# A prelude rebuilt: x products first, scores as rows, half of the adjacency turned inside the attention

### What is the reference?

```python
def setup_inputs(seed=0):                # x (2048, 512), adj (2048, 2048) of 0.0 and 1.0 with its diagonal 1.0
    ...                                  # W (8, 512, 64), a1, a2 (8, 64), pairs (10000, 2), Wq, Wk (512, 512)

def _L0_gnn_ref(x, adj, W, a1, a2, W1, b1, W2, b2, W3, b3, W4, b4):
    Wh = jnp.einsum('nf,hfd->hnd', x, W)
    e_src = jnp.einsum('hnd,hd->hn', Wh, a1)
    e_dst = jnp.einsum('hnd,hd->hn', Wh, a2)
    e = jax.nn.leaky_relu(e_src[:, :, None] + e_dst[:, None, :], 0.2)
    e = jnp.where(adj[None] > 0, e, -9e15)
    att = jax.nn.softmax(e, axis=-1)
    h = jax.nn.elu(jnp.einsum('hnm,hmd->hnd', att, Wh))
    enc = jnp.transpose(h, (1, 0, 2)).reshape(x.shape[0], -1)
    out = jax.nn.relu(enc @ W1.T + b1)
    out = jax.nn.relu(out @ W2.T + b2)
    out = jax.nn.relu(out @ W3.T + b3)
    return out @ W4.T + b4

x = _layernorm(x + _L0_gnn_ref(x, adj, ...))
# _L1_gnn_ref: q, k = x[sub] @ Wq.T + bq, x[obj] @ Wk.T + bk per pair; their scores are scattered into a
# sparse 2048 x 2048 attention, softmax over it and the mean of 8 heads; times x
x = _layernorm(x + _L1_gnn_ref(x, adj, pairs, Wq, bq, Wk, bk))
```

### What does the change do?

x and the vectors a1, a2 are loaded from ScalarE's queue at the start, and x products wait for W alone, not for `Wa`. The scores are formed with `Wa` as the stationary operand, so that they come out as rows; `Wa` is made by four wide VectorE instructions in place of sixteen, and the row extremes are taken block by block. The broadcast of the pair keys moves ahead of the small loads and of most x tiles in SyncE's queue. The weights of the network are transposed between x tiles. Adjacency tiles 0 to 7 are still transposed beside x tiles 8 to 15; tiles 8 to 15 are transposed in units 0 and 1, one after each eight matmuls, and Wk and Wq in units 2 and 3. The first block of rows is stored and loaded ahead of the other three; U is scaled head by head in units 1 to 3. Denominators go through SyncE's queue instead of ScalarE's. The result of a unit is divided one unit later, as before, but unit 0 is now written out by itself (no dummy unit ahead, no `bank_set`).

```diff
-            for u in range(2):
-                sp.dma_start(x_in[u], a["x"][u * P:(u + 1) * P, :]).then_inc(x_in_s[u], 16)
+            sp.wait_ge(pair_step, 3)
+            sp.dma_start(f_dram, f_row).then_inc(f_out, 16)
...
+            sp.wait_ge(f_out, 16)
+            for q in range(4):
+                part = slice(q * ET // 4 * P, (q + 1) * ET // 4 * P)
+                sp.dma_start(pair_rows[:, part], f_dram.rearrange("t e -> (t e)")[part].partition_broadcast(P)
+                             ).then_inc(f_in[q], 16)
+                if q < 2:
+                    load_x(q + 2)
...
+            for i in range(4, NT):
+                load_x(i)
...
+                if i in (6, 7):
+                    load_adj(i - 6)
+                if i == 8:
+                    sp.dma_start(Wkr, a["Wk"].rearrange("(o p) n -> p o n", p=P)).then_inc(wqk_in, 16)
+                if i >= 9:
+                    load_adj(i - 7)
+            for i in (9, 10, 11):
+                load_adj(i)
+
...
+            sp.wait_ge(r_ready, 1)
+            sp.dma_start(r_view[:, 0, :], s_rows[:, 0, :]).then_inc(r_out, 16)
+            sp.wait_ge(r_out, 16)
...
+                load_r(0, u)
+            sp.wait_ge(r_ready, 2)
+            sp.dma_start(r_view[:, 1:NB, :], s_rows[:, 1:NB, :]).then_inc(r_out, 16)
+            load_adj(12)
...
+            sp.wait_ge(r_out, 32)
+            load_adj(13)
+            load_r(1, 0)
+            load_adj(14)
+            load_r(1, 1)
+            for m in range(1, NB * H // 2):
+                compact_denominators(m - 1)
+                if m == 1:
+                    load_adj(15)
+                if m == 2:
+                    sp.wait_ge(adj_cast, NT)
+                    sp.dma_start(Wqr, a["Wq"].rearrange("(o p) n -> p o n", p=P)).then_inc(wqk_in, 16)
+                spread_reciprocals(m - 1)
...
             def x_transposed(i):
...
+                pe.wait_ge(x_in_s[i % 2], i // 2 * 16 + 16)
+                if i >= 2:
+                    pe.wait_ge(xT_sb, i - 1)
+                for k in range(KT):
+                    last = tr(ps[:, 2 + i % 2, k * P:(k + 1) * P], x_in[i % 2][:, k * P:(k + 1) * P], ident[:, :])
+                last.then_inc(xT_ps, 1)
...
             def x_products(i):
...
+                pe.wait_ge(xT_sb, i + 1)
...
+                for k in range(KT):
+                    last = mm(ps[:, 4 + i % 2, :], xT[i % 2][:, k * P:(k + 1) * P], W_in[:, k, :], start=(k == 0),
+                              stop=(k == KT - 1))
+                last.then_inc(wh_ps, 1)
+
+            def e_products(i):
+                if i == 0:
+                    pe.wait_ge(wa_ready, 2)
+                if i >= 8 and i % 4 == 0:
+                    pe.wait_ge(e_sb, i // 4 - 1)
+                for k in range(KT):
+                    last = mm(ps[0:40, 6 + i // 4 % 2, i % 4 * P:(i % 4 + 1) * P], Wa[:, k, :], xT[i % 2][:, k * P:(k + 1) * P],
+                              start=(k == 0), stop=(k == KT - 1))
+                last.then_inc(e_ps, 1)
+
+            def adj_transposed(i):
...
+                elif i > NT // 2:
+                    pe.wait_ge(adj_sb1, NT // 2 + 2 * (i - NT // 2 - 1))
+                elif i == 0:
+                    pe.wait_ge(wt_sb, WB)
+                else:
...
+                    pe.wait_ge(adj_sb1, i)
                 for half in range(2):
...
-            with pe.Fori(0, NT // 4) as i_:
-                x_transposed(i_ * 2)
-                x_products(i_ * 2)
...
+            pe.wait_ge(wh_in, 16 * KT)
+            x_transposed(0)
+            x_transposed(1)
+            x_products(0)
+            x_products(1)
+            x_transposed(2)
+            x_transposed(3)
+            e_products(0)
+            e_products(1)
+            for i in range(2, NT):
+                x_products(i)
+                e_products(i)
+                if i + 2 < NT:
+                    x_transposed(i + 2)
+                if i - 2 < WB:
+                    w_transposed(i - 2)
+                if i >= NT // 2:
+                    adj_transposed(i - NT // 2)
+
+            pe.wait_ge(limit_step, 2)
+            for t in range(NT):
+                last = tr(ps[:, 6, t * H:(t + 1) * H], d_rows[:, t // 4, t % 4 * P:(t % 4 + 1) * P], ident[32:32 + H, 32:32 + H])
+            last.then_inc(limit_step, 1)
+
+            def weights_transposed(step):
+                first = 4 * WB + 16 * (1 - step)
+                pe.wait_ge(wqk_in, 16 * (step + 1))
+                if step:
+                    pe.wait_ge(wqk_sb, 4)
+                else:
+                    pe.wait_ge(adj_sb1, NT // 2 + NT)
                 for k in range(16):
-                    last = tr(ps[:, 2 + k // 4, (k % 4) * P:(k % 4 + 1) * P], chunks[first + k], ident[:, :])
+                    last = tr(ps[:, 4 + k // 4, (k % 4) * P:(k % 4 + 1) * P], chunks[first + k], ident[:, :])
                 last.then_inc(wqk_ps, 1)
-                for i in range(*((NT // 2 + 1, 3 * NT // 4 + 1) if first > 4 * WB else (3 * NT // 4 + 1, NT))):
-                    adj_transposed(i - i % 2, i % 2)
-                pe.wait_ge(wqk_sb, 4 if first > 4 * WB else 8)
-
-
...
-            for k in range(8):
-                last = mm(ps[:, 2 + k // 4, (k % 4) * P:(k % 4 + 1) * P], ones[:, :], ones[:, :], start=True, stop=True)
-            last.then_inc(bank_set, 1)
...
+            for m in range(NB):
...
+                for u in range(2):
+                    pe.wait_ge(us_ready, 2 * u + 2)
+                    for j in range(NT):
+                        pe.wait_ge(P_ready, (2 * m + u) * NT + j + 1)
+                        mm(ps[:, 2 * (m % 2) + u, :], Us[u][:, j, :], Pw[j % NP_BUF], start=(j == 0),
+                           stop=(j == NT - 1)).then_inc(P_free, 1)
+                        if m < 2 and j % 8 == 7:
+                            adj_transposed(NT // 2 + 4 * m + 2 * u + j // 8)
+                        elif m >= 2 and (u, j) == (1, 7):
+                            weights_transposed(m - 2)
+            with pe.Fori(1, H // 2) as hp:
                 with pe.Fori(0, NB // 2) as b2:
                     for v in range(2):
                         m = hp * NB + b2 * 2 + v
-                        pe.wait_ge(att_ev, m * 2 + 1)
+                        pe.wait_ge(att_ev, m * 2 - 2)
...
+            x_copy(0)
+            x_copy(1)
+            for i in range(NT):
+                if i == NT - 1:
+                    e_copy(3)
+                wh_copy(i)
+                if i + 2 < NT:
+                    x_copy(i + 2)
+                if i % 4 == 3 and i < NT - 1:
+                    e_copy(i // 4)
+                if 0 <= i - 2 < WB:
+                    w_copy(i - 2)
+                if i == NT // 2 - 1:
+                    adj_cast_and_sum(0)
+                    act.wait_ge(idx_ready, 1)
+                if i >= NT // 2:
+                    if i < NT - 1:
+                        adj_cast_and_sum(i - NT // 2 + 1)
+                    adj_half(i - NT // 2)
...
+            act.wait_ge(limit_step, 1)
+            fn(s_rows[:, 0, :], s_rows[:, 0, :], ACT.Exp, scale=0.8).then_inc(r_ready, 1)
+            adj_cast_and_sum(8)
+            act.wait_ge(limit_step, 3)
+            fn(ED[:, :, :].rearrange("p t h -> p (t h)"), ps[:, 6, 0:NT * H], ACT.Exp).then_inc(ed_ready, 1)
+            fn(q_col[:, :, :].rearrange("p t h -> p (t h)"), ps[:, 6, 0:NT * H], ACT.Exp, scale=-0.8).then_inc(ed_ready, 1)
+            act.wait_ge(ed_ready, 2)
+            sums_spread(0, 0)
+            act.wait_ge(rest_arg, 1)
+            fn(s_rows[:, 1:NB, :], s_rows[:, 1:NB, :], ACT.Exp, scale=0.8).then_inc(r_ready, 1)
+            sums_spread(0, 1)
+            adj_cast_and_sum(9)
...
+            for i in range(12, 14):
+                adj_both(i)
+                adj_cast_and_sum(i + 2)
+            elu_exp(0)
+            adj_both(14)
+            denominators(1, 1)
+            adj_both(15)
+            elu_exp(1)
+            weights_kept(0)
+            denominators(2, 0)
+            elu_exp(2)
+            weights_kept(1)
+            act.wait_ge(u_ready, H - 2)
+            with act.Fori(1, H // 2) as hp:
...
-                    own_step(v.tensor_tensor(wa_tmp, W_in[:, k, :], a_in[w], ALU.mult))
-                    v.tensor_reduce(Wa[:, k, w * H:(w + 1) * H], wa_tmp.rearrange("p (h d) -> p h d", h=H),
-                                    AX.X, ALU.add).then_inc(wa_ready, 1)
-                    dve.wait_ge(wa_ready, 2 * k + w + 1)
+            dve.wait_ge(wh_in, 16 * KT)
+            dve.wait_ge(att_in, 32)
+            for w in range(2):
+                own_step(v.tensor_tensor(wa_tmp[w], W_in, a_in[w].unsqueeze(1).broadcast_to([P, KT, F]), ALU.mult))
+                v.tensor_reduce(Wa[:, :, 32 * w:32 * w + H], wa_tmp[w].rearrange("p k (h d) -> p k h d", h=H),
+                                AX.X, ALU.add).then_inc(wa_ready, 1)
 
...
+            def adj_copies(i):
+                diagonal(i)
```

(277 more changed lines are left out.)

190 lines of the change are left out of this document (67 added, 123 removed).

### What did one profiled run look like?

One profiled execution on the slowest core, in us unless ns is written; L12 is line 12 of the kernel. 1 busy time (PEld: TensorE's weight loads), 2 busy tenths in 40 slices (PEclk: granted clock), 3 DMA queues, 4 the chain that ended last, 5 costly groups with the idle time before them and its releaser, 6 DMA issues.

```text
span 1195.9 us, 14191 instructions
## 1 busy us (share of the span) xinstructions
PE 1081.6 (90%) x3685; PEld 521.2 (44%) x3709; DVE 859.2 (72%) x1496; ACT 319.4 (27%) x526; POOL 630.6 (53%) x580
## 2 busy tenths in 40 slices
PE   3999579999999999999999799989899998968991
PEld 2556444444444444444444344444344443544440
DVE  4821669999999999999964855556777775147776
ACT  1256550011001100200137633331111112042442
POOL 0022334444688888788006777006777777147750
PEclk9999679999999999999999999999899999977996
DMA  8665401111101111111022023326788887357763
GB/s 239 230 238 208 163 25 41 30 27 27 27 27 36 27 27 27 27 37 35 18 79 72 10 89 109 116 106 183 247 265 256 273 267 227 131 185 204 209 176 141
DMA packets 74832, 145.42 MB, mean 122 GB/s; under 512 B 27575, under 2 KB 28804, under 8 KB 72230
## 3 DMA queue, kind: packets, MB, share of 16 engines
q1 hardware_dynamic: 38150, 77.43, 19.3%
q0 software_dynamic: 29408, 63.08, 18.2%
q10 hardware_dynamic: 7232, 4.40, 1.3%
HBM read 127.52 MB, written 17.33 MB: 121 GB/s over the span
## 4 chain that ended last, share of the span: by engine, by line
PE 73%; POOL 10%; DVE 6%; issue 5%; ACT 3%; DMA 1%; SPq 0%; DVEq 0%; ACTq 0%; POOLq 0%
PE ps L702 37%; PE ps L759 9%; POOL arena L572 7%; PE ps L907 6%; PE ps L633 5%; PE ps L782 4%; POOL arena L579 4%; PE ps L710 2%; PE ps L742 2%; PE ps L635 1%; PE ps L649 1%; ACT arena L949 1%; PE ps L894 1%; DVE adjT L1578 1%; DVE stats L1582 1%
## 5 line engine op out<-in xcount | busy, mean ns | idle before, releaser
L702 PE MATMUL ps<-arena 128*128 128x512 f32 x1024 | 441.8, 595 | 1.6 <-DVE arena L1302 1.6
L1302 DVE SCALAR_TENSOR_TENSOR arena<-arena,q_col,adjT 128x512 f32<-128x512 f32 x512 | 372.5, 749 | 39.1 <-PE ps L702 4.1
L702 PEld LDWEIGHTS ps<-arena 128*128 128x128 f32 x1024 | 195.5, 191 | 247.4 <-issue 159.4
L541 POOL DMA_INDIRECT t_dram<-eid,tidx x80 | 90.6, 1132 | 214.0 <-DMA t_dram<-eid,tidx 151.3
L782 PE MATMUL ps<-U,adjT 128*128 128x512 bf16 x492 | 150.4, 385 | 5.5 <-ACT adjT L1134 4.0
L572 POOL DMA_INDIRECT arena<-k_dram,srt x94 | 92.4, 983 | 87.0 <-DMA k_dram<-arena 58.6
L557 POOL DMA_INDIRECT s_dram<-pay,addr x80 | 87.5, 1094 | 89.4 <-DVE addr L1356 65.3
L547 POOL DMA_INDIRECT t_got<-t_dram,tidx x80 | 106.1, 1326 | 25.5 <-issue 24.1
L550 POOL DMA_INDIRECT ef<-in_adj,fn_i x80 | 104.4, 1305 | 25.4 <-issue 25.4
L759 PE MATMUL ps<-WT,arena 128*128 128x512 f32 x256 | 112.6, 593 | 1.6 <-ACT arena L1081 1.6
L782 PE MATMUL ps<-arena,adjT 128*128 128x512 bf16 x252 | 96.9, 384 | 0.1
(11 more groups left out here) (286 smaller groups left out, 1221.0 us busy)
## 6 DMA issues: line engine op xcount, KB each, us to landing
arena<-in_adj SPq DMA_DIRECT2D x16, 1024.0 KB, 5.4
arena<-q_dram SPq DMA_DIRECT2D x43, 256.0 KB, 4.1
arena<-r_dram SPq DMA_DIRECT2D x32, 256.0 KB, 3.3
adjT<-f_dram SPq DMA_DIRECT2D x4, 1280.0 KB, 7.7
arena<-in_x SPq DMA_DIRECT2D x16, 256.0 KB, 3.3
den<-rden_dram ACTq DMA_DIRECT2D x32, 128.0 KB, 2.9
U<-in_x SPq DMA_DIRECT2D x2, 2048.0 KB, 10.0
x_dram<-arena SPq DMA_DIRECT2D x16, 256.0 KB, 2.1
```

What stands on the lines that cost most here:

```text
L541: nc.gpsimd.indirect_dma_start(out=t_dram, out_offset=bass.IndirectOffsetOnAxis(ap=tidx[:, t:t + 1], axis=0), in_=eid[:, t:t + 1], in_offs ...
L702: mm(ps[:, 2 * v + u, :], Us[u][:, j, :], Pw[j % NP_BUF], start=(j == 0), stop=(j == NT - 1)).then_inc(P_free, 1)
L1302: v.scalar_tensor_tensor(out=Pw[j % NP_BUF], in0=r_b[u], scalar=q_col[:, j, ds(hp * 2 + u, 1)], in1=adjT[:, j, ds(b * BLK, BLK)], op0=ALU.max,
```

### How fast was the old version?

| what | value |
|---|---|
| median of three runs | 1199.05 us (1198.92 to 1203.43) |
| the profiled execution's own time | 1197.63 us |
| its span | 1195.9 us |
| TensorE busy | 1081.6 us, 90% of the span |
| VectorE busy | 859.2 us, 72% |
| ScalarE busy | 319.4 us, 27% |
| GpSimd busy | 630.6 us, 53% |
| mean granted TensorE clock | 0.951 of full |
| chain that ended last, share on TensorE | 73%, of it 37% in the units' matmuls (line 702) |

### What was expected?

No unit ran until 166 us, then TensorE bound the units at 27.6 us each. The first unit starting 45 us earlier, less some 11 us paid back in units 0 to 3, left 34 us: 1165 us, range 1150 to 1181.

### Faster or slower?

Run time went down by 0.68%.

The changed kernel takes 1192.24 us (median of five runs, 1189.84 to 1196.62) against 1200.3 us for the kernel before beside it (1198.92 to 1203.43): ratio 0.9932, 95% interval 0.9904 to 0.9961. The gain is 8.1 us, where 34 were forecast. The profiled execution of the changed kernel is its slowest, 1196.62 us with a span of 1194.9; the stretch behind the units lasts 595.3 us in it (1194.9 less 599.6) and 588.1 in the profile before. The program there is the same; TensorE was busy some 6 us longer in it (523.7 us against 517.7) at a granted clock of 0.93 instead of 0.94. What follows therefore reads the time up to the end of the units.

A forecast was written before the change was run, and what follows sets the result against it.

The forecast's parts named there:

- no wait for the vectors: Start of the x phase: x products waited for the vectors until 22.80 us, and the change removes that wait.
- the start of the first attention unit: End of the prelude: the first unit starts near 121 us, 45 us earlier than in the kernel before.
- The x phase ends near 110 us: Prelude: with W landed near 11.8 us, x work ends near 104, plus 6 us for x tiles 2 to 5.
- Limits, exponential, store and load of the first rows, 11 us: Between x phase and first unit: these steps take some 11 us, with the store and load behind adjacency loads.
- Units 0 to 3 pay 11 us back for the transposes moved into them: Units 0 to 3: eight tiles at 0.92 us and 32 weight transposes cost some 11 us with brief waits.
- GpSimd's chain of scatters stays ahead, and what the units gain is kept: Behind the units: GpSimd waits 65.3 us for addresses, so units ending 34 us earlier move all behind them up.
- The other side: units 0 and 1 stop and go at a clock of 0.59: Units 0 and 1: late tiles keep the clock low, costing about 38 us more; 1203 us; slower by over 0.5%: 0.03.
- A reading: TensorE "mostly idle" from 140 to 160 us in the kernel before: Last part before the first unit: TensorE called mostly idle, busy 12.49 us of 20 at a clock of 0.59.

The follow-up runs named there:

- the fastest variant: Changed kernel with x tiles from tile 10 on issued one adjacency tile earlier and adjacency tile 11 issued behind the first rows: 1167.31 us, ratio 0.9727.
- the four variants of the changed kernel: x tiles one adjacency tile earlier, 1169.22 us; adjacency tile 11 behind first rows, 1183.89; both, 1167.31; both plus x tiles 2, 3 ahead of key broadcasts, 1168.06.

### Why was the prediction wrong?

The direction and the mechanism of the gain were right (no wait for the vectors, late adjacency tiles within the units); the forecast of 1165 us failed on the start of the first attention unit, which was to come at 121 us and came at 145.16. The main cause is a circle of waits in the changed prelude: in SyncE's queue each x tile from tile 10 on stands behind an adjacency load, that load waits for a cast on ScalarE, and ScalarE comes to the next cast only after it has copied the x tile. While that circle turned, the casts were 9.0 us apart, and issuing each of these x tiles one adjacency tile earlier, with no other edit, made them 5.97 us apart, moved the first unit from 145.16 to 122.71 us, and the kernel from 1192.24 to 1169.22 us (0.9932 and 0.9746 of the kernel before). Of the 22.4 us by which the first unit moved, 2.7 are an earlier first cast in that execution, which the edit does not explain.

- **The x phase ends near 110 us (step that failed).** The sum took TensorE's 90 us of work, started it at 12 us instead of 24 and added 2 us of weight transposes and 6 for x tiles behind the key broadcasts. The phase ended at 129.5. The 90 us were taken as a pace that would stay, but that pace hung on the order of the loads and casts, which the change altered. In the kernel before, x tile 11 stood behind the load that waits for the first cast, and the copy of tile 11 stood ahead of the fourth cast: three casts for each trip round. In the changed one x tile 10 stands behind that load, and its copy is ahead of the second cast already: one cast for each trip. The trip (cast 1.9, issue 0.4, x tile 5.0 to 5.3, transposes 0.7 to 1.1, copy 0.6: some 9 us) then no longer hides behind a tile's work of 6 us on TensorE. With the x tiles one place further ahead, two casts a trip, the phase ended at 107.1 us (last score products at 106.1, last transposes 1.0), so the sum without the circle was sound as a whole. Its 6 us for x tiles behind the key broadcasts is not measured by itself; in that run TensorE stood idle 1.55 and 0.83 us for two such tiles.
- **Limits, exponential, store and load of the first rows, 11 us (mis-sized).** They took 15.7 us, from 129.5 to 145.16. The store stood behind one more adjacency load that waits for a cast, and then behind its megabyte. With that load alone moved behind the rows the store took 1.45 us instead of 4.67, these steps 10.0 us, the first unit came 6.2 us earlier, and the kernel took 1183.89 us.
- **Units 0 to 3 pay 11 us back for the transposes moved into them.** Right but for 1.6 us: all 16 units together, from the first one's start to the last one's end, took 454.4 us instead of 441.8, 12.6 more.
- **GpSimd's chain of scatters stays ahead, and what the units gain is kept.** Right: GpSimd still waited 56.1 us for the addresses formed after the last unit (28.9 in the fastest variant), and the units' end came 8.2 us earlier as the median fell by 8.1. In the four variants of the changed kernel that were run, the profiled end of the units came 15.6 to 35.2 us earlier than before and the median fell by 15.6 to 32.2, at most 3.0 us less.
- **The other side: units 0 and 1 stop and go at a clock of 0.59.** It did not come: the granted clock was 0.81 in the first 15 us of units and 1.00 from 160 to 272 us, where TensorE was busy 111.64 of 112 us.
- **A reading: TensorE "mostly idle" from 140 to 160 us in the kernel before.** It was busy 12.49 of 20 us, more than half, at a clock of 0.59; the sum does not use the word.

The two mis-sized steps are 19.5 and 4.7 us, together the 24.2 us by which the first unit missed 121 us; with the 1.6 us of the units they make 25.8 of the 25.9 us by which the gain (8.1 us) fell short of the 34 forecast. With both undone the first unit started at 118.70 us and the kernel took 1167.31 us, inside the range of 1150 to 1181.

### What carries over to other kernels?

When loads of two streams share one queue that issues in order, write down for each load what it waits for and which loads that wait holds back; then look for a way back from the held load to the waited-for event. If there is one, the period cannot be shorter than the whole trip divided by the number of tiles that the order lets through in one trip. Here one tile a trip gave 9.0 us; for two the rule gives 4.5, below the 5.97 us of TensorE's own work, and TensorE's pace is what was measured, so the runs show that the circle no longer bound and not the 4.5 itself. One place in a queue was worth 23 us. The mark of such a circle in a profile is a chain that repeats with no engine full; busy time by engine, taken from another order of the loads, says nothing about it.

### What did the runs show of the hardware?

Here a small transfer took longer behind a large one in its queue. The store of the first rows, 16 KB, took 4.67 us behind an adjacency tile of 1,024 KB and 1.45 without it; an x tile of 256 KB took 5.0 to 5.3 us right behind such a tile, where the median of the x tiles in the kernel before, only some of which stand behind one, is 3.3 us. The Trainium skill says in "DMA: Bandwidth & Descriptors", section "Queues, rings and completion order", that on each transfer engine the descriptors of one issuing queue are consumed in ring order; the traces agree, by the numbers above.

TensorE's first 16 matmuls of 512 columns, from 13.95 us, took 8.93 us in the changed kernel and 8.47 to 9.25 in its four variants, while later ones took 3.44 us for 8, though the granted clock of 12 to 27 us reads 1.00. The first 16 of the units, from 145.16 us, took 9.86 us and later ones 6.92; there the granted clock reads 0.62 in the 15 us before, in which TensorE was busy 1.87 us, and 0.81 in the 15 us from 145. What slows the first 16 of the kernel at a clock that reads 1.00 no run here takes apart.
